# Attention units on the engines' streams: eight copies in a row against a hardware loop of two turns over three units

**Trace summary.** How to read it: one execution, slowest core, us unless ns; L and a number is a source line. 1 busy time by engine, 2 the same in 40 slices (tenths; PEclk the granted TensorE clock), 3 DMA queues, 4 the chain that set the end, 5 groups by cost and what they waited for, 6 DMA issues and landing times. The chain is left out here.

```text
span 2207.7 us, 31616 instructions
## 1 busy us (share of the span) xinstructions
PE 1941.4 (88%) x11568; PEld 1126.6 (51%) x11568; DVE 1485.0 (67%) x2689; ACT 1171.6 (53%) x2385; POOL 570.5 (26%) x491
## 2 busy tenths in 40 slices
PE   6389999996999987999988389999996599999997
PEld 4012322223778755877755113333332477777776
DVE  3678888853656545665644388888871478788787
ACT  2227777773555543655543316776675254545454
POOL 1630000000333320433310222112221135344444
PEclk9569999997899998999998659999999689899999
DMA  1200000001000000000000210000001100000000
GB/s 60 88 35 23 23 23 31 15 1 64 7 6 6 6 0 15 6 6 6 6 0 0 83 45 25 25 26 25 25 4 25 44 1 1 0 0 0 0 0 19
DMA packets 47981, 42.68 MB, mean 19 GB/s; under 512 B 36093, under 2 KB 39549, under 8 KB 44941
## 3 DMA queue, kind: packets, MB, share of 16 engines
q1 hardware_dynamic: 47256, 39.32, 5.4%
q10 hardware_dynamic: 576, 2.16, 0.3%
q0 software_dynamic: 64, 0.07, 0.0%
HBM read 32.79 MB, written 8.39 MB: 19 GB/s over the span
## 5 line engine op out<-in xcount | busy, mean ns | idle before, releaser
L820 DVE TENSOR_REDUCE att_neg_max<-psum 128x1 f32<-128x1024 f32 x512 | 603.6, 1220 | 146.2 <-PE psum L698 142.4
L802 ACT ACTIVATE att_probs<-psum 128x512 f32<-128x512 f32 x1024 | 532.6, 604 | 315.9 <-PE psum L721 315.9
L698 PE MATMUL psum<-att_k_op,att_q_op 72*128 72x512 bf16 x1024 | 337.6, 414 | 60.4 <-PEq L357 50.2
L721 PE MATMUL psum<-att_q_op,att_k_op 74*128 74x512 bf16 x1024 | 312.0, 386 | 13.9 <-ACT att_probs L802 8.2
L1731 ACT ACTIVATE moe_hidden<-psum,moe_b 128x512 f32<-128x512 f32 x256 | 168.8, 689 | 136.7 <-PE psum L74 116.2
L721 PEld LDWEIGHTS psum<-att_q_op,att_k_op 74*128 74x128 bf16 x1024 | 81.5, 97 | 270.3 <-ACT att_probs L802 196.6
L738 PE MATMUL psum<-att_probs,att_v 128*32 128x512 f32 (+2 forms) x1664 | 203.9, 560 | 0.5 <-ACT att_sums L793 0.4
L698 PEld LDWEIGHTS psum<-att_k_op,att_q_op 72*128 72x128 bf16 x1024 | 95.5, 100 | 202.0 <-DVE att_neg_max L820 71.2
L62 DVE CAST moe_hidden_high<-moe_hidden 128x512 fp32r<-128x512 f32 x256 | 148.9, 599 | 41.6 <-ACT moe_hidden L1731 41.6
L908 POOL TENSOR_TENSOR att_diag<-att_probs,att_triangle 128x512 f32<-128x512 f32 x64 | 82.5, 1289 | 313.7 <-ACT att_probs L802 292.2
L1286 ACT ACTIVATE win_p<-win_sm,win_nb,win_q_scale 128x192 f32<-128x192 f32 x256 | 137.6, 539 | 42.8 <-DVE win_nb L1347 41.8
(11 more groups left out here) (226 smaller groups left out, 3195.2 us busy)
## 6 DMA issues: line engine op xcount, KB each, us to landing
att_q_op<-qk_parts SPq DMA_DIRECT2D x48, 192.0 KB
att_k_op<-qk_parts SPq DMA_DIRECT2D x48, 192.0 KB
win_w_pair<-in_win_wj SPq DMA_DIRECT2D x9, 320.0 KB, 3.0
win_table<-in_xpos SPq DMA_DIRECT2D x1, 2048.0 KB, 10.0
moe_w<-in_moe_w SPq DMA_DIRECT2D x2, 1024.0 KB, 6.0
x_ch<-in_x ACTq DMA_DIRECT2D x1, 1024.0 KB, 4.9
qk_parts<-rot_hi SPq DMA_DIRECT2D x4, 256.0 KB, 2.5
qk_parts<-rot_mid SPq DMA_DIRECT2D x4, 256.0 KB, 2.7
```

The source lines that it names most:

```text
L698: last = pe.matmul(buf[:, half * CHUNK:(half + 1) * CHUNK], q_op[r][0:SPLIT_ROWS, j, t * P:(t + 1) * P], k_op[r][0:SPLIT_ROWS, j, half * C ...
L721: mm = pe.matmul(st_bank[(r + e) % 3], k_op[r][:, j, t * P:(t + 1) * P], q_op[r][:, j, half * CHUNK:(half + 1) * CHUNK], start=True, stop= ...
L802: ins = act.activation(probs[:, s % PB, j, :], st_bank[(r + e) % 3], ACT.Exp, scale=scale)
L820: ins = dve.tensor_reduce(neg[:, t, j:j + 1], buf, AX.X, ALU.max, negate=True)
```

**Starting point.**

| what | value |
|---|---|
| time, median of 3 | 2210.05 us (2209.67 to 2213.51) |
| profiled execution: time, span | 2209.67 us, 2207.7 us |
| PE busy | 1941.4 us (88%), 11568 matmuls |
| DVE busy | 1485.0 us (67%) |
| ACT busy | 1171.6 us (53%) |
| POOL busy | 570.5 us (26%) |
| first exponential of stage one, last of stage two | 140.8 us, 1693.0 us |
| instructions in all | 31616 |

**Computes.**

```python
# layer 0: q, k, v from h; elu + 1 and rotary on q, k
attn = softmax(einsum("bhnd,bhmd->bhnm", q, k) / sqrt(8))
out0 = einsum("bhnm,bhmd->bhnd", attn, v) + depthwise_conv3(v)
# layer 1: plain q, k, v; softmax over all keys, then the upper triangle is kept
p = softmax(einsum("bhqd,bhkd->bhqk", q, k) / 16) * triu(ones)
z = einsum("bhqk,bhkd->bhqd", p, v)
```

**Patch.** The helper `loop`, which the streams of TensorE, ScalarE, VectorE and GpSimd call once in each attention stage, writes unit 0 and unit 7 as before and puts units 1 to 6 into a hardware loop: two turns, each over three units written out. In it the unit's number is `i * 3 + (u + 1)` with `i` in a register of the engine, so semaphore targets and the addresses that use the unit's number are computed on the engine's sequencer; the ring index stays a constant. Nothing joins the engines at the loop's edges. SyncE's stream stays written out.

```diff
         def loop(engine, body):
 
 
-            for it in range(UNITS):
-                body(it, it - 1 if it else None, it // RING, it % RING)
+            body(0, None, 0, 0)
+            with engine.Fori(0, (UNITS - 2) // RING) as i:
+                for u in range(RING):
+                    body(i * RING + (u + 1), i * RING + u, i + (u + 1) // RING, (u + 1) % RING)
+            body(UNITS - 1, UNITS - 2, (UNITS - 1) // RING, (UNITS - 1) % RING)
```

**After the run.** The kernel now needs 0.86% more time.

The changed kernel takes 2224.77 us (median of 13, 2216.59 to 2235.49) against 2207.05 us (13, 2201.84 to 2219.46) for the kernel before: ratio 1.0086, 95% interval 1.0062 to 1.0108, so slower by 14 to 24 us.

A forecast was written before the change was run, and what follows sets the result against it. The prediction took TensorE to bound both attention stages. From 2210 us it added 13.4 us for register operations and 0.6 us for two back edges, about 2224 us, range 2208 to 2262.

The forecast's parts named there:

- TensorE sets the pace: In both attention stages TensorE bounds the time: busy 55.00 of 55.00 us, VectorE 47.48 and ScalarE 39.94.
- tens of ns between a semaphore and its instruction reach the path: Within a 2.84 us attention step, a few tens of ns more there land on the path once or twice.
- the register term: TensorE's register operations after the fourth score's wait: 70 ns a step, 192 steps over two stages, 13.4 us.
- its seven waits: TensorE's waits per step (four scores, two maxima, one values group): 0.27 to 0.53 us sequencer time, mostly hidden behind queued matmuls.
- ScalarE's extra work fits its idle time: In the attention loops, ScalarE's added register operations, 35 ns each, fit its idle time, as VectorE's do.
- the two branches back cost 0.6 us together: Attention loops' two taken back edges: a 208 ns branch after 38 ns of addition, under 0.3 us each.
- The strongest counter-case: Sequencers run ahead of every wait, register work wholly hidden, only back edges remain: 2210.6 us, or 2208; no separate chance given.
- each of the seven waits drains TensorE's queue: Rival: every such wait in a step empties the queue for two operations, 0.53 us a step, some 2312 us; held unlikely.

**Why the time came out at 2224.77 us, and what the prediction had wrong.**

The main cause has two parts of nearly the same size. The change made the kernel 17.7 us slower by the medians (ratio 1.0086, 1.0062 to 1.0108), and 24.0 us slower in the two attention stages of the profiled executions. 12.6 us of these come from the computed targets of semaphore waits, practically all from one register operation on ScalarE in each step; 11.4 us come from the hardware loop's two branches back, where TensorE stood waiting for code and then ran at half clock. (A step is four score tiles, their four exponentials and one product with the values; a unit has 16 steps, and six units of each stage are in the loop.)

The forecast was 2224 us, and its direction and total were right. That the total came out so well was largely luck: it set out from 2210 us where the kernel before measured 2207.05, and added 14.0 us where 17.7 were measured. Of its two terms one had the right size and the wrong engine, and the other was too small by more than ten times.

- **That TensorE sets the pace, and that tens of ns between a semaphore and its instruction reach the path: right.** The loop of first score, first exponential and fourth score (they share a bank) has no slack: 0.07 us more ahead of the exponential made the step 2.91 us instead of 2.84.
- **That the register term is 70 ns a step and 13.4 us in all: right in size, wrong in place.** Measured were 66 ns a step, 12.6 us. I had put it on TensorE's sequencer, behind the fourth score's wait. With only TensorE's stream looped, eight steps took 23.37 us as before the change, although TensorE did all its register operations; with only ScalarE's looped they took 23.88. So TensorE's operations hide behind queued matmuls, as the prediction granted for most of its seven waits and as held for the one behind the fourth score too. That the size agreed is luck.
- **That ScalarE's extra work fits its idle time: wrong, and this is the step that failed for the first part.** The first exponential of a step has two waits, the score's and that for the values three steps back. Before the change the second was a record of its own, met long before, and the exponential carried the score's wait. With computed targets the score's wait sits on the register operation (35 ns) that computes the second target. It is issued only when the score has come, just where ScalarE is late already, and the exponential starts 0.50 us after its score's matmul instead of 0.43. With the two waits exchanged, and every operation kept, it was 0.43 again and eight steps took 23.37 us. ScalarE is idle 27% of the time (39.94 of 55 us busy) because it waits for the path, and what follows its wait lies on it.
- **That the two branches back cost 0.6 us together: wrong.** I took 208 ns from the edge of another loop. Here TensorE's branch took 3.31 and 4.07 us, and the time lost at both edges, with what ScalarE's gap adds, was 11.4 us. With the middle units written out but the registers kept, the long half units were gone and the kernel's ratio fell to 1.0050. That the branch waits for code is shown in the first stage: without a prefetch hint the second turn loaded nine packets of 16 KB over TensorE's instruction queue, one of them during the branch; with the hint none, the branch took 0.26 us and the stretch of 26.85 us became 23.89. The other loop's short branches had no such packet near them. In the second stage two packets came during the branch of 4.07 us; there the hint did nothing (3.48 us), and why is open. The Trainium skill, "Runtime: NRT & Kernel Launch", section "Instruction fetch mechanics", says that a taken branch whose target lies outside the stretch of code held forces a fetch before execution goes on; the 3.31 us here, with a packet of code inside, beside the 0.21 us of the other loop without one agree with it.
- **The clock adds to the stall.** In the first stage TensorE had no matmul for 2.00 us at the edge; behind it the granted clock read 0.76, 0.50 and 0.88 in the next three rows of the profile's windows (0.50 is the 1.2 GHz level), and the next eight steps took 26.15 us instead of 23.88. At least 2.3 of the 5.2 us lost at that edge are this aftermath. Where the hint took the pause away, the clock read 1.00 throughout. Where only ScalarE's stream was looped, TensorE was still busy 3.25 of 4.00 us at the edge, and the clock stayed at 1.00 too.
- **The strongest counter-case** was that sequencers run ahead of every wait and all is hidden. For TensorE's register operations it holds, as its stream looped alone showed. For VectorE and GpSimd it holds as well: with TensorE written out and ScalarE's waits exchanged inside its loop the kernel took 2207.08 us beside 2208.75 for the kernel before, ratio 1.0000 (0.9978 to 1.0021). That each of the seven waits drains TensorE's queue, 0.53 us a step, is out: a step grew by 0.07.

What stays open: the stages lost 24.0 us in one profiled execution of each kernel, at the upper end of the interval of the medians (14 to 24 us); the rest of the kernel varied by 14 us between profiled executions without regard to the edits, so the two figures can't be brought closer. The split of 12.6 and 11.4 us is of single executions as well: the register part was 12.3 to 12.6 us, while the part of TensorE's branch came out at 13.7 us with its stream looped alone.

**What to carry to other kernels.**

What stands between the last wait to be met and its instruction lies on the path, even on an engine that is mostly idle. Where an instruction has two waits, look in the trace which of them the instruction carries; it should be the late one. With computed targets that took writing the late wait last. With constants it took writing it first: in the written-out units the exchanged order made the exponential wait 0.39 us instead of 0.33. Price a hardware loop's branch back by its own body: here one turn of some 140 us of TensorE's work cost 3 to 4 us at the branch and a clock drop behind it, while a loop elsewhere in the same kernel paid 0.2 us; the packets of the instruction queues show whether a turn's code is loaded again. And look for the loss in the distance of a repeated landmark, since the busy share read 55.00 of 55.00 with and without it.

**What the runs showed of the hardware that I had not expected.**

- Taken branches of TensorE between 0.2 us and 4.4 us in one kernel's variants (0.208 median in the pair loop; 3.31, 4.07 and 4.39 in the attention loops), and on ScalarE a branch record of 54 ns with the next instruction 2.5 us later: the stall stands in the branch's record on one engine and behind it on the other.
- A prefetch hint that brought TensorE's branch from 3.31 to 0.26 us in one stage and left it at 3.48 in the other. In the first it didn't bring the code earlier: TensorE's instruction queue moved no packet from 304 to 475 us, where the same turn had loaded nine without the hint.
- The same wait can stand on three kinds of record. With the score's wait on a 35 ns register operation ScalarE's exponential started 0.07 us later than with the wait on the exponential itself, and 0.06 us later with it on a 17 ns semaphore record.
- A pause of 2.00 us in TensorE's matmuls was followed by a granted clock that read 0.50 some us later (half speed, 1.2 GHz), where it had read 1.00 before the pause.
